# Local attention: the mask moves from a TensorE matmul to a VectorE add in PSUM

**Profile.** The page is one execution under the profiler, slowest core; times in us unless marked ns, Lnnn a source line. Parts: engine busy times, 40 slices in busy tenths (PEclk is TensorE's granted clock), DMA queues, the critical chain, the costliest instruction groups (busy, mean ns, idle before and its releaser), DMA issues.

```text
span 430.5 us, 18332 instructions; the slowest of 8 cores (422.3 to 430.6 us)
## 1 busy us (share of the span) xinstructions
PE 388.7 (90%) x7606; PEld 312.0 (72%) x7606; DVE 305.7 (71%) x822; ACT 304.6 (71%) x928; POOL 218.8 (51%) x251
## 2 busy tenths in 40 slices
PE   6889888799999999999899999999988786797886
PEld 5667656578887878787778878787877775564765
DVE  2599976576867676767646767676766676998396
ACT  2398834779797979797958989897959573565341
POOL 1045573785757575757536676665644100675010
PEclk8699989999999999999969999999989999899999
DMA  6993006000052005100510033000000000000000
GB/s 165 317 317 119 0 2 196 5 4 3 4 196 56 3 4 198 52 4 5 196 53 4 3 117 135 3 3 3 5 3 3 2 3 2 0 0 2 2 2 12
DMA packets 10478, 23.70 MB, mean 55 GB/s; under 512 B 1086, under 2 KB 8476, under 8 KB 9628
## 3 DMA queue, kind: packets, MB, share of 16 engines
q1 hardware_dynamic: 10396, 22.54, 16.5%
HBM read 22.40 MB, written 0.13 MB: 52 GB/s over the span
## 4 chain that ended last, share of the span: by engine, by line
PE 67%; DVE 16%; issue 7%; ACT 6%; DMA 2%; POOL 1%; SPq 1%; DVEq 0%; POOLq 0%; ACTq 0%
PE PS L486 12%; PE PS L537 6%; PE PS L563 5%; PE PS L508 5%; PE PS L576 5%; PE PS L518 4%; PE PS L1060 4%; PE PS L1049 3%; PE PS L1033 3%; PE PS L523 3%; DVE lk L816 3%; PE PS L623 2%; PE PS L601 2%; PE PS L532 2%; DVE bm L1195 2%
## 5 line engine op out<-in xcount | busy, mean ns | idle before, releaser
L706 ACT ACTIVATE SH<-PS,nb,rq 128x64 f32<-128x64 f32 x192 | 75.7, 409 | 17.1 <-DVE nb L829 16.9
L946 POOL TENSOR_TENSOR rt<-rt,LT 128x512 f32<-128x512 f32 x48 | 61.3, 1278 | 44.1 <-DVE rt L793 44.1
L955 POOL TENSOR_TENSOR qk<-t,rt 128x512 f32<-128x512 f32 x48 | 61.2, 1276 | 2.1 <-DVE t L803 0.4
L963 POOL TENSOR_TENSOR SH<-SH,rs 128x256 f32<-128x256 f32 x48 | 29.5, 614 | 57.2 <-DVE rs L838 57.2
L486 PE MATMUL PS<-XS,WL 128*128 128x128 f32 x384 | 56.1, 290 | 2.3 <-DVE XS L328 1.1
L486 PEld LDWEIGHTS PS<-XS,WL 128*128 128x128 f32 x384 | 47.2, 194 | 5.1 <-issue 2.6
L672 ACT ACTIVATE sq<-PS 128x512 f32<-128x512 f32 x48 | 28.5, 594 | 17.0 <-DVE rt L793 16.9
L706 ACT ACTIVATION_READ_ACCUMULATOR SH<-PS,nb,rq 128x1 f32 x192 | 39.8, 207 | 0.0
L563 PE MATMUL PS<-lpt,lv 32*64 32x64 f32 (+1 forms) x1728 | 35.8, 221 | 2.7 <-ACT lv L682 1.0
L803 DVE TENSOR_TENSOR t<-PS,LT 128x512 f32<-128x512 f32 x48 | 33.1, 689 | 5.9 <-ACT sq L672 5.8
L563 PEld LDWEIGHTS PS<-lpt,lv 32*64 32x64 f32 x1728 | 30.3, 134 | 8.4 <-DVE lpt L846 2.1
(11 more groups left out here) (199 smaller groups left out, 919.8 us busy)
## 6 DMA issues: line engine op xcount, KB each, us to landing
WL<-in_wl SPq DMA_DIRECT2D x6, 2048.0 KB, 10.2
WB<-in_w SPq DMA_DIRECT2D x8, 512.0 KB, 8.7
W<-in_f SPq DMA_DIRECT2D x6, 341.0 KB
WM<-in_wmod SPq DMA_DIRECT2D x2, 384.0 KB, 6.0
W<-in_f SPq DMA_DIRECT2D x6, 128.0 KB
TAB<-in_tabs SPq DMA_DIRECT2D x1, 512.0 KB, 7.0
WG<-in_wgu SPq DMA_DIRECT2D x2, 128.0 KB, 5.2
W<-in_f SPq DMA_DIRECT2D x6, 42.5 KB
```

Of the source, the lines that this page charges most:

```text
L706: x = e.activation(pe_[:, p, u * DH:(u + 1) * DH], PS[:, B_ITEM[n % 2], u * DH:(u + 1) * DH], ACT.Exp, bias=nb[:, p, u:u + 1], scale=rq[:, ...
L946: e.tensor_tensor(x, x, table, ALU.mult).then_inc(s_t2, 1)
L955: e.tensor_tensor(qk[:, p, :], t1[:, p, :], rt[:, p, :], ALU.add).then_inc(s_add, 1)
L963: e.tensor_tensor(pn[:, p, 0:256].rearrange("p (g k) -> p g k", g=4), pe_[:, p, 0:256].rearrange("p (g k) -> p g k", g=4), rs[:, p, 0:4].u ...
```

**Starting point.**

| | before |
|---|---|
| time, median of 3 runs | 432.89 us (432.64 to 433.0) |
| profiled execution: its own time | 432.8 us |
| profiled execution: span of the slowest core | 430.6 us (others 422.3 to 430.5) |
| TensorE matmul busy | 388.7 us, 90% of the span |
| VectorE busy | 305.7 us, 71% |
| ScalarE busy | 304.6 us, 71% |
| GpSimd busy | 218.8 us, 51% |
| chain that ended last | TensorE 67%, VectorE 16%, issue 7%, ScalarE 6% |

**Task.**

```python
def local_attention(q, k, v):            # DEPTH = 6 times
    bk2, bv2 = look(bk), look(bv)        # the window before, and this one: 64 keys
    # jb == -1: the keys in front of the first window
    mask = (it < jb) | (it > jb + w) | (jb == -1)
    sim = einsum('bhwie,bhwje->bhwij', bq, bk2) * 8.0
    sim = where(mask, -finfo.max, sim)
    attn = softmax(sim, -1)
    return einsum('bhwij,bhwje->bhwie', attn, bv2)

def attn_layer(x, Wqkv, qs, ksc, Wo):
    q, k, v = heads(x @ Wqkv)
    q, k = rotary(l2norm(q) * qs), rotary_inverse(l2norm(k) * ksc)
    return local_attention(q, k, v) @ Wo

for i in range(6):
    x = attn_layer(shift_tokens(x), ...) + x
    x = ffn_layer(shift_tokens(x), ...) + x
```

**Patch.** The mask matmul in front of the scores is gone, and with it the identity in bf16; the score matmuls start their own regions. The mask is kept in f32, and VectorE adds it to the scores in PSUM, in place, in front of the row maxima, which wait for it. In the norms, the 16 one-column matmuls of the queries now stand in front of the 256-column matmul of the keys. The stage lists of the four engines are put into another order.

```diff
--- before.py
+++ after.py
@@ -92,9 +92,8 @@
         TAB = sb("TAB", [P, 4, S])
         LT = sb("LT", [P, 2, 4, S])
         MSK = sb("MSK", [P, 2, P])
-        MSKB = sb("MSKB", [P, 2, 2 * P], BF16)
+        MSKB = sb("MSKB", [P, 2, 2 * P])
         MAT = sb("MAT", [P, 5, P])
-        IDB = sb("IDB", [P, P], BF16)
         CT = sb("CT", [P, 2])
         CE = sb("CE", [P, 2])
         CR = sb("CR", [P, 2])
@@ -197,6 +196,7 @@
         s_vev = sem("s_vev")
         s_sc = sem("s_sc")
         s_mx = sem("s_mx")
+        s_md = sem("s_md")
         s_nb = sem("s_nb")
         s_exp = sem("s_exp")
         s_rs = sem("s_rs")
@@ -336,8 +336,6 @@
                 chain(e.tensor_copy(MSKB[:, j, :].rearrange("p (u k) -> p u k", u=4),
                                     MSK[:, 1:2, 0:DH].broadcast_to([P, 4, DH])))
             chain(e.memset(MSKB[:, 0, 0:WIN], MASKED))
-            e.wait_ge(s_mat[1], 16)
-            chain(e.tensor_copy(IDB[:, :], IDN))
 
         def mod_pool(e):
             one, gate = MOD[:, 1, 1:6:3], MOD[:, 1, 2:6:3]
@@ -515,13 +513,12 @@
                 e.wait_ge(s_sq, n + 1)
                 if n >= 2:
                     e.wait_ge(s_exp, n - 1)
-                e.matmul(PS[:, B_ITEM[n % 2], 0:2 * HALF], ONES, sq[:, p, 2 * HALF:4 * HALF], start=True, stop=True)
-
                 for u in range(4):
                     for c, r, q in HEADS:
                         a = c * HALF + u * WIN
-                        i = e.matmul(PS[q, B_ITEM[n % 2], 2 * HALF + u:2 * HALF + u + 1], sq[:, p, a:a + WIN],
-                                     ONES[:, r.start:r.start + 1], start=True, stop=True)
+                        e.matmul(PS[q, B_ITEM[n % 2], 2 * HALF + u:2 * HALF + u + 1], sq[:, p, a:a + WIN],
+                                 ONES[:, r.start:r.start + 1], start=True, stop=True)
+                i = e.matmul(PS[:, B_ITEM[n % 2], 0:2 * HALF], ONES, sq[:, p, 2 * HALF:4 * HALF], start=True, stop=True)
                 i.then_inc(s_ssq, 1)
 
             def scores(n):
@@ -529,15 +526,12 @@
                 l, j, g = place(n)
                 p = n % 2
                 e.wait_ge(s_kn, n + 1)
-                e.matmul(PS[:, B_ITEM[n % 2], 0:4 * DH], IDB[:, :], MSKB[:, j, :], start=True, stop=False,
-                         skip_group_check=True)
                 for u in range(4):
                     for c, r, q in HEADS:
                         a = j * HALF + u * WIN
                         i = e.matmul(PS[q, B_ITEM[n % 2], u * DH:(u + 1) * DH],
                                      qk[r, p, c * HALF + u * WIN:c * HALF + (u + 1) * WIN],
-                                     lk[r, 2 * g + c, a:a + 2 * WIN],
-                                     start=False, stop=(u == 3), skip_group_check=True)
+                                     lk[r, 2 * g + c, a:a + 2 * WIN], start=True, stop=True)
                 i.then_inc(s_sc, 1)
 
             def values(n):
@@ -653,11 +647,11 @@
                          WB[:, 2 * INNER + t * P:2 * INNER + (t + 1) * P], start=True, stop=True).then_inc(s_early, 1)
 
             rounds([
-                (values, 4, -3), (project, 4, 0), (scores, 4, -1), (half_centre, 1, 0), (project, 4, 1), (project_v, 4, 0),
-                (half_variance, 1, 0), (early, 8, -1), (norms, 4, 0), (project, 4, 2), (norms, 4, 1), (project_out, 4, -3),
-                (early, 8, 0), (values, 4, -2), (scores, 4, 0), (values, 4, -1), (scores, 4, 1), (early, 8, 1),
-                (project_out, 4, -2), (project_out, 4, -1), (project_v, 4, 2), (early, 8, 2), (centre, 1, -1), (norms, 4, 2),
-                (variance, 1, -1), (early, 8, 3), (values, 4, 0), (project, 4, 3), (scores, 4, 2), (early, 8, 4), (early, 8, 5),
+                (values, 4, -3), (project, 4, 0), (scores, 4, -1), (half_centre, 1, 0), (project_v, 4, 0), (norms, 4, 0),
+                (half_variance, 1, 0), (early, 8, -1), (project, 4, 1), (project, 4, 2), (values, 4, -2), (scores, 4, 0),
+                (early, 8, 0), (norms, 4, 1), (project_out, 4, -3), (project_out, 4, -2), (values, 4, -1), (early, 8, 1),
+                (scores, 4, 1), (project_out, 4, -1), (project_v, 4, 2), (early, 8, 2), (norms, 4, 2), (centre, 1, -1),
+                (project, 4, 3), (early, 8, 3), (variance, 1, -1), (values, 4, 0), (scores, 4, 2), (early, 8, 4), (early, 8, 5),
                 (gate, 1, -1), (hidden, 1, -1), (early, 8, 6), (project_out, 4, 0), (norms, 4, 3), (down, 1, -1)],
                 (half_centre, half_variance, early))
 
@@ -775,10 +769,10 @@
 
             rounds([
                 (norms, 4, -1), (exps_high, 4, -2), (evac_early, 8, -2), (evac, 4, -3), (squares, 4, 0), (magnitudes, 2, 0),
-                (exps_low, 4, -1), (exps_high, 4, -1), (half_square, 1, 0), (squares, 4, 1), (evac_early, 8, -1), (evac_v, 4, 0),
-                (half_deviation, 1, 0), (norms, 4, 0), (evac_early, 8, 0), (norms, 4, 1), (squares, 4, 2), (evac, 4, -2),
+                (evac_v, 4, 0), (exps_low, 4, -1), (half_square, 1, 0), (norms, 4, 0), (evac_early, 8, -1), (exps_high, 4, -1),
+                (half_deviation, 1, 0), (squares, 4, 1), (evac_early, 8, 0), (evac, 4, -2), (squares, 4, 2), (norms, 4, 1),
                 (exps_low, 4, 0), (evac, 4, -1), (evac_early, 8, 1), (magnitudes, 2, 1), (exps_high, 4, 0), (exps_low, 4, 1),
-                (exps_high, 4, 1), (evac_early, 8, 2), (spread, 1, -1), (evac_v, 4, 2), (evac_early, 8, 3), (norms, 4, 2),
+                (evac_v, 4, 2), (evac_early, 8, 2), (exps_high, 4, 1), (spread, 1, -1), (evac_early, 8, 3), (norms, 4, 2),
                 (deviation, 1, -1), (evac, 4, 0), (gate_table, 1, -1), (squares, 4, 3), (evac_early, 8, 4), (gates, 1, -1),
                 (exps_low, 4, 2), (evac_early, 8, 5)],
                 (evac_early, magnitudes, half_square, half_deviation))
@@ -823,6 +817,11 @@
                 p = n % 2
                 e.wait_ge(s_sc, n + 1)
                 top = PS[:, B_ITEM[n % 2], 4 * DH:4 * DH + 4]
+
+                l, j, g = place(n)
+                x = PS[:, B_ITEM[n % 2], 0:4 * DH]
+                e.tensor_tensor(x, x, MSKB[:, j, :], ALU.add).then_inc(s_md, 1)
+                e.wait_ge(s_md, n + 1)
                 e.tensor_reduce(top, PS[:, B_ITEM[n % 2], 0:4 * DH].rearrange("p (u k) -> p u k", u=4),
                                 AX.X, ALU.max).then_inc(s_mx, 1)
                 e.wait_ge(s_mx, n + 1)
@@ -913,10 +912,10 @@
 
             rounds([
                 (sums, 4, -2), (quantize, 7, -1), (partners, 4, 0), (join, 2, 0), (maxima, 4, -1), (rotary, 4, 0), (quantize, 7, 0),
-                (partners, 4, 1), (sums, 4, -1), (turn, 4, -2), (rotary, 4, 1), (half_apply, 1, 0), (partners, 4, 2), (keys, 4, 0),
-                (turn, 4, -1), (keys, 4, 1), (maxima, 4, 0), (rotary, 4, 2), (maxima, 4, 1), (quantize, 7, 1), (quantize, 7, 2),
-                (middle, 1, -1), (sums, 4, 0), (turn, 4, 0), (quantize, 7, 3), (keys, 4, 2), (quantize, 7, 4), (normed, 1, -1),
-                (partners, 4, 3), (maxima, 4, 2), (rotary, 4, 3), (quantize, 7, 5), (sums, 4, 1), (gated, 1, -1), (turn, 4, 1),
+                (turn, 4, -2), (partners, 4, 1), (keys, 4, 0), (partners, 4, 2), (half_apply, 1, 0), (sums, 4, -1), (rotary, 4, 1),
+                (turn, 4, -1), (maxima, 4, 0), (keys, 4, 1), (maxima, 4, 1), (middle, 1, -1), (quantize, 7, 1), (quantize, 7, 2),
+                (sums, 4, 0), (rotary, 4, 2), (turn, 4, 0), (quantize, 7, 3), (sums, 4, 1), (quantize, 7, 4), (partners, 4, 3),
+                (keys, 4, 2), (normed, 1, -1), (maxima, 4, 2), (quantize, 7, 5), (rotary, 4, 3), (gated, 1, -1), (turn, 4, 1),
                 (finish, 1, -1), (join, 2, 1), (keys, 4, 3)],
                 (quantize, join, half_apply))
 
@@ -968,9 +967,9 @@
                 quant_pool(e, 2 + n)
 
             rounds([
-                (rotated, 4, 0), (add, 4, 0), (rotated, 4, 1), (divide, 4, -1), (add, 4, 1), (table, 2, 4), (rotated, 4, 2),
-                (signs, 2, 0), (table, 2, 5), (divide, 4, 0), (signs, 2, 1), (add, 4, 2), (rotated, 4, 3), (divide, 4, 1),
-                (add, 4, 3), (divide, 4, 2)],
+                (rotated, 4, 0), (add, 4, 0), (rotated, 4, 1), (divide, 4, -1), (add, 4, 1), (rotated, 4, 2), (divide, 4, 0),
+                (signs, 2, 0), (add, 4, 2), (table, 2, 4), (signs, 2, 1), (divide, 4, 1), (rotated, 4, 3), (table, 2, 5), (add, 4, 3),
+                (divide, 4, 2)],
                 (signs,))
 
         def score_bank(k, n, j):
```

**Estimate beforehand.** The prediction took TensorE to bound the kernel between about 100 and 300 us. It summed -8.5 for removed matmuls, +2.5 for new waits and +2 for weight loads to -4, so 428.9 us, range 423.5 to 435.

**Effect.** The edit cost 1.9% of the run time.

The changed kernel takes 441.79 us against 432.76 us, slower by 1.9% (ratio 1.0194, 95% interval 1.0149 to 1.0239). The prediction was 428.9 us. The median of 441.79 us includes one execution of 467.9 us in the chip's slower state; from here on every time is a median without such executions, which is 440.8 us for the changed kernel, 8.0 us above the 432.8 of before.

What follows compares the result with a forecast made beforehand.

Steps and rivals of the forecast that it cites:

- TensorE bounds the stack, so its 8.5 us of mask matmuls come back: Between about 100 and 300 us TensorE sets the pace; removing the mask matmuls of 48 items returns at most 8.5 us.
- The add makes 2.5 us of new waits: VectorE's add between scores and exponentials, about 0.45 us per item, brings 2.5 us of waits and pipeline fill and drain.
- Key norms behind query norms cost 2 us for exposed weight loads: In the norms, 128-wide key weights load exposed behind one-column matmuls; some 8 to 10 net cost 1.5 to 2 us.
- The new orders only serve to hide this: The engines' new queue orders only hide the longer chain and exposed loads; they got no term of their own.
- The forecast's other side: Longer VectorE and ScalarE chain limits; TensorE waits 0.25 us or more per item, 12 us, giving 436 us; slower: 0.25.

**Why the prediction was wrong.**

The change made the kernel 1.9% slower where 4 us faster (428.9) was forecast: 441.8 us by the recorded median and 440.8 by the medians compared here, against 432.8 before. The main cause: moving the mask from TensorE to VectorE returned little of the matmul's time and put an operation of 425 ns into a chain of VectorE and ScalarE that had no room for it. With the mask alone moved, lists and norms as before, the kernel took 440.0 us, 7 of the 8 us. In the stack of local attention, from its first shuffle to its last residual update on the median core, leaving the mask out altogether gave 3.1 us, and adding zeros on VectorE with the matmul kept cost 6.1 us.

The new stage lists, the fixed orders in which the engines run their stages, are a second cause that stands behind the first. Alone, with the mask matmul kept, they cost 11 us (443.7 us). Each of the two is enough for the loss, and together they do not add up: on top of the lists, moving the mask cost 1.7 us more (445.4 us), and the new order of the norms then took 4.6 us off. A kernel with the new lists and norms that keeps the matmul was not run, so what moving the mask costs beside both is open. Step by step:

1. *TensorE bounds the stack, so its 8.5 us of mask matmuls come back.* The first half was right for the kernel before, the size was not. Without any mask TensorE was busy 6.3 us less in the stack, and 3.1 us of that returned as waits, 2.3 of them as stops with no releaser in the profile. The stack became 3.1 us shorter, not 8.5, and the kernel as a whole took 435.7 us, 2.9 more than before: the stack started 2.8 us later (step 5), and on the slowest core, with stops of 1.77, 2.23 and 1.56 us, it lasted 282.2 us, where the longest before was 281.0. One stop of 1.77 us, in the middle of a group of small matmuls, was followed by a stretch at a mean granted clock of 0.66, which includes time at the lower level, 1.2 GHz, and a projection of 2.08 instead of 1.16 us. The timing of the stops points at instruction fetches: in all kernels of this study, each of the 74 stops of 0.8 us or more ended 2.1 to 3.3 us after a packet of the instruction queue had begun, and such packets come only about every 5 us. All stops that ended in this way make 1.6 us on the median core before and 3.3 without any mask. Why there are more of them without the mask matmuls was not tested. The Trainium skill, "Runtime: NRT & Kernel Launch", section "Instruction fetch mechanics", says that instructions arrive in blocks of 16 KiB with 256 instructions each; the 60 packets (0.98 MB) of the instruction queue on the page before fit the 15,212 TensorE instructions there (60 x 256 = 15,360). That page also says the fetch is hidden by the rate of issue; by the timing measured here it was not, at these places.

2. *The add makes 2.5 us of new waits.* It was mis-sized: 6.1 us in the stack with the old lists and the matmul kept (the kernel took 439.3 us), and 3.9 us in the time, 2.4 in the stack, under the new lists (440.8 against 436.9 us without it). The estimate looked at VectorE's share and took a share below TensorE's for room. The share was about right, 46.5 us in 60 where 47 was forecast, though 11 items ran in that stretch and not 13 to 14. But each item runs through norms, keys, scores, add, maxima and exponentials one after the other, and two banks hold only two items. With the zeros added, ScalarE's wait for the biases of the exponentials rose from 15.6 to 25.8 us on one core, its queue is in fixed order, and TensorE waited 4.6 us more for other engines and was busy 2.1 us longer. The forecast's other side, TensorE waiting 0.25 us or more per item for a longer chain of VectorE and ScalarE, was right in its direction but not in its amount: the add alone brought 0.10 us per item. In the changed kernel TensorE waited 21.8 us more than before, 0.45 us per item, but most of that is the lists': with the lists alone changed it was already 15.7 us more.

3. *Key norms behind query norms cost 2 us for exposed weight loads.* Wrong in its sign. This part alone made the kernel faster, 429.5 us, ratio 0.9925 (0.9897 to 0.9952), and within the change, with mask and lists new, it saved 4.6 us (445.4 to 440.8; 3.2 in the stack). The norms' block is as long either way (0.90 us); the following stage gains, as its 128-wide weights load behind 256 columns and not behind one-column matmuls: 0.53 us and not 0.64 for four matmuls of the output projection, whose first load began 0.22 us ahead of it and not together with it. The prediction had read the load at the front of the block and not the one behind it.

4. *The new orders only serve to hide this.* They cost 11 us by themselves (443.7 us), since TensorE then waits 18 us for the scaled keys instead of 4, and they keep these waits with the mask on VectorE or without any mask. With mask and norms changed they gain 1 us at most (441.8 us with the old lists and 440.8 with the new, overlapping intervals): they shift the waits from copies to keys. The forecast gave the lists no term, though a queue order made for another balance can cost more than the operations it arranges.

5. *Not foreseen: the stack starts 2.7 us later*, at 71.9 instead of 69.2 us. With the matmul went GpSimd's 0.52 us copy of the identity into bf16, far off TensorE's path. So GpSimd's next product (128x1024, 2.1 us) came 0.38 us ahead of a VectorE operation with two inputs in SBUF, which then took 2.00 us and not 0.42, and the copy out of PSUM behind it, for which TensorE waits, was 2 us late. With that useless copy put back the stack started at 69.3 us and the kernel took 437.7 us; in all eleven kernels the start is at 69 to 70 us with the copy and at 72 us without. The Trainium skill, "SBUF — State Buffer", section "Who interferes with whom", says that a VectorE instruction with two SBUF inputs contends with a GpSimd one that reads SBUF, that the loser blocks for the whole instruction, and that issue order decides which; by that rule, the trace agrees, 2.00 us against 0.42.

The steps add up in the time: 2.9 us lost with the mask left out (the later start included), 4.3 more with the add (435.7 to 440.0), 0.8 for norms and lists together (to 440.8), 8.0 in all. In the stack of the median core the same steps are 3.1 gained, 6.7 lost and 3.7 lost, which with 2.7 at the start makes 10.0; these rest on one profiled execution each. What stays open is why the norms' order, which saved 3 us of stack before and 3.2 under the new lists, saved nothing with the mask moved and the old lists (440.0 to 441.8 us, intervals overlapping, at a lower clock in that one profile).

**What to carry to other kernels.**

Before an operation is moved off the busiest engine, write down the serial chain of one item through all engines and the number of items in flight: a busy share of 70% on the receiving engine is no room if its operation lies between two waits of others. Price the removal by leaving the work out and the addition by adding a null operation, each alone; here that gave 3.1 and 6.1 us of the stack, which settled this part. Price a new queue order alone too: here it cost 11 us, and no sum of the parts showed it. And when work disappears from an engine that is off the path, look at which operation of a neighbour its next long one now meets.

**What the runs showed of the hardware.**

- A VectorE operation on SBUF beside a GpSimd one can last about as long as GpSimd's: 128x256 with two SBUF inputs took 2.00 us and not 0.42. In the stack even a 128x4 `tensor_scalar` with one input, median 170 ns, took 1.06 us at 164.73 us, until GpSimd's 128x512 product (from 164.50 us, 1.27 us long) was done; right behind it came the keys for which TensorE waited. The copy out of PSUM, started at 57.16 us during GpSimd's product, took its usual 0.69 us.
- Taking 48 matmuls out of a dense TensorE queue raised its stops without a releaser from 2.1 to 4.4 us in the stack, and to 6.0 with mask and norms changed; in the kernels where TensorE waits 25 us or more for others they are 0.4 to 2.2 us. The long ones, 0.8 us and more, all ended 2.1 to 3.3 us after a packet of the instruction queue had begun; the kernel before has them too, one of 2.37 us that ended at 216.30 us on one core.
- The add of 128x256 in PSUM, in place, with an f32 operand in SBUF takes 425 ns, as long as the maximum over the same scores.
